# Negated scores copied to SBUF with their minimum, and one exponential per tile of keys

## The diff under test

VectorE now multiplies each chunk of scores by -1, writes it to the SBUF tile E and takes its minimum in the same instruction; after the fourth chunk of a tile it takes the minimum over the four. TensorE may reuse the score buffer once that copy is done. ScalarE runs one exponential over all 4096 columns of a tile, in place in E, with scale -1 and the tile's minimum as bias, and its running sum is the denominator. The steps that rescale chunks are gone. GpSimd computes the reciprocal (a power of -1) and a weight per row instead of one per chunk. The places of some weighted sums (units) in TensorE's order are moved.

```diff
...
                 if due(n - 1 if at_start else n - 2):
-                    pe.wait_ge(exp_done, n - 1 if at_start else n - 2)
+                    pe.wait_ge(chunk_copied, n - 1 if at_start else n - 2)
...
-            UNITS = {6: (1, 2), 11: (3, 5, 6)}
-            LATE_UNITS = {0: (7, 9), 3: (10, 11)}
+            UNITS = {6: (1, 2), 7: (3,), 11: (5, 6, 7)}
+            LATE_UNITS = {0: (9, 10), 3: (11,)}
...
-            def exp_chunk(i, first, slot, b, bset):
-                j, ch = slot // NCHUNK, slot % NCHUNK
-                if ch == 0:
-                    last_use = TILES * i + first + j - (5 if isinstance(b, int) and b > 0 else 6)
-                    if due(last_use + 1):
-                        act.wait_ge(r_tile_done, last_use + 1)
-                    if not isinstance(b, int):
-                        act.wait_ge(pool_steps, POOL_STEPS * i + 3 * (b - 3) + j + 1)
-                    elif b == 0 and due(i):
-                        act.wait_ge(pool_steps, POOL_STEPS * i - 2 + j)
-                    elif b == 2 and j == 2 and due(i):
-                        act.wait_ge(pool_steps, POOL_STEPS * i)
-                act.wait_ge(max_ready, SLOTS * i + NCHUNK * first + slot + 1)
-                nc.scalar.activation(E[bset][j][:, ch * CHUNK:(ch + 1) * CHUNK].rearrange("p (h n) -> p h n", h=2),
-                                     S[score_buffer(first, slot)][:, :, :], ACT.Exp, bias=nmax[bset][:, j, ch:ch + 1],
-                                     accum_out=zc[bset][:, j, ch:ch + 1]).then_inc(exp_done, 1)
-            def exp_maxima(B, tiles, bset):
-                act.wait_ge(dmax_ready, B + 1)
-                nc.scalar.activation(emax[bset][:, 0:tiles, :], dmax[bset][:, 0:tiles, :], ACT.Exp).then_inc(emax_ready, 1)
+            def exp_tile(n, j, bset):
+                act.wait_ge(row_min_ready, n + 1)
+                nc.scalar.activation(E[bset][j][:, :], E[bset][j][:, :], ACT.Exp, bias=row_min[bset][:, j:j + 1], scale=-1.0,
+                                     accum_out=zsum[bset][:, j:j + 1]).then_inc(exp_done, 1)
...
                     for h in range(ROUND):
-                        b = len(HEAD) + ROUND * it + h
                         bset = set_of(parity, len(HEAD) + h)
                         for slot in range(NCHUNK * 3):
-                            if att:
-                                exp_chunk(i, BODY_FIRST + 3 * ROUND * it + 3 * h, slot, b, bset)
                             if att and slot == 0:
-                                exp_maxima(batch_index(i, b) - 1, 3, 1 - bset)
+                                exp_tile(TILES * i + BODY_FIRST + 3 * ROUND * it + 3 * h - 1, 2, 1 - bset)
+                            if att and slot in (3, 7):
+                                exp_tile(TILES * i + BODY_FIRST + 3 * ROUND * it + 3 * h + slot // NCHUNK, slot // NCHUNK, bset)
...
-            def chunk_max(i, first, slot, bset):
+            def copy_chunk(i, first, slot, b, bset):
+                j, ch = slot // NCHUNK, slot % NCHUNK
+                if ch == 0:
+                    last_use = TILES * i + first + j - (5 if isinstance(b, int) and b > 0 else 6)
+                    if isinstance(b, int) and (b, j) == (2, 2):
+                        last_use = TILES * i - 4
+                    if due(last_use + 1):
+                        dve.wait_ge(r_tile_done, last_use + 1)
+                    if not isinstance(b, int):
+                        dve.wait_ge(pool_steps, POOL_STEPS * i + 3 * (b - 3) + j + 1)
+                    elif b == 0 and due(i):
+                        dve.wait_ge(pool_steps, POOL_STEPS * i - 2 + j)
+                    elif b == 2 and j == 2 and due(i):
+                        dve.wait_ge(pool_steps, POOL_STEPS * i)
                 n = SLOTS * i + NCHUNK * first + slot + 1
                 dve.wait_ge(scores_ready, n)
-                dve.tensor_reduce(nmax[bset][:, slot // NCHUNK, slot % NCHUNK:slot % NCHUNK + 1],
-                                  S[score_buffer(first, slot)][:, :, :], AX.XY, ALU.max, negate=True).then_inc(max_ready, 1)
-                return n
-            def all_max(done, tiles, bset):
-                dve.wait_ge(max_ready, done)
-                dve.tensor_reduce(nall[bset][:, 0:tiles], nmax[bset][:, 0:tiles, :], AX.X, ALU.min).then_inc(nall_ready, 1)
-            def max_differences(B, tiles, bset):
-                dve.wait_ge(nall_ready, B + 1)
-                dve.tensor_tensor(dmax[bset][:, 0:tiles, :], nall[bset][:, 0:tiles].unsqueeze(2).to_broadcast([P, tiles, NCHUNK]),
-                                  nmax[bset][:, 0:tiles, :], ALU.subtract).then_inc(dmax_ready, 1)
-            def weighted_sums(B, tiles, bset):
-                dve.wait_ge(emax_ready, B + 1)
-                dve.tensor_tensor(zz[bset][:, 0:tiles, :], zc[bset][:, 0:tiles, :], emax[bset][:, 0:tiles, :], ALU.mult).then_inc(zz_ready, 1)
-            def denominators(B, tiles, bset):
-                dve.wait_ge(zz_ready, B + 1)
-                dve.tensor_reduce(zsum[bset][:, 0:tiles], zz[bset][:, 0:tiles, :], AX.X, ALU.add).then_inc(zsum_ready, 1)
-                dve.wait_ge(zsum_ready, B + 1)
-                dve.reciprocal(rz[bset][:, 0:tiles], zsum[bset][:, 0:tiles]).then_inc(rz_ready, 1)
+                dve.tensor_scalar(E[bset][j][:, ch * CHUNK:(ch + 1) * CHUNK].rearrange("p (h n) -> p h n", h=2),
+                                  S[score_buffer(first, slot)][:, :, :], -1.0, None, ALU.mult, ALU.min,
+                                  accum_out=chunk_min[bset][:, j, ch:ch + 1]).then_inc(chunk_copied, 1)
+                if ch == NCHUNK - 1:
+                    dve.wait_ge(chunk_copied, n)
+                    dve.tensor_reduce(row_min[bset][:, j:j + 1], chunk_min[bset][:, j, :], AX.X, ALU.min).then_inc(row_min_ready, 1)
...
             def weights(B, first, tiles, bset):
-                pool.wait_ge(rz_ready, B + 1)
+                pool.wait_ge(exp_done, first + tiles)
                 if due(first - 3):
                     pool.wait_ge(r_tile_done, first - 3)
-                pool.tensor_tensor(wsum[bset][:, 0:tiles, :, DH:2 * DH],
-                                   emax[bset][:, 0:tiles, :].unsqueeze(3).to_broadcast([P, tiles, NCHUNK, DH]),
-                                   rz[bset][:, 0:tiles].unsqueeze(2).unsqueeze(3).to_broadcast([P, tiles, NCHUNK, DH]),
-                                   ALU.mult).then_inc(wsum_ready, 1)
+                pool.tensor_tensor(rz[bset][:, 0:tiles], zsum[bset][:, 0:tiles], minus_one[:, 0:tiles], ALU.pow).then_inc(rz_ready, 1)
+                pool.wait_ge(rz_ready, B + 1)
+                on_its_own(pool, B + 1)
+                pool.tensor_copy(wsum[bset][:, 0:tiles, DH:2 * DH],
+                                 rz[bset][:, 0:tiles].unsqueeze(2).to_broadcast([P, tiles, DH])).then_inc(wsum_ready, 1)
...
                 step = POOL_STEPS * i + 3 + n
                 part = E[bset][j][:, 0:2 * QUARTER].rearrange("p (c g e r) -> p c g e r", c=2, g=2, e=2)[:, :, :, 0, :]
-                weight = wsum[bset][:, j, 0:2, DH].unsqueeze(2).unsqueeze(3).to_broadcast([P, 2, 2, ROWS])
                 sums = pool_sum[:, :].rearrange("p (c g r) -> p c g r", c=2, g=2)
                 if j == 0:
-                    pool.wait_ge(wsum_ready, B + 1)
-                pool.tensor_tensor(part, part, weight, ALU.mult).then_inc(pool_scaled, 1)
+                    pool.wait_ge(rz_ready, B + 1)
+                    on_its_own(pool, B + 1)
+                pool.tensor_scalar(part, part, rz[bset][:, j:j + 1], 1.0, ALU.mult, ALU.mult).then_inc(pool_scaled, 1)
...
```

More of the change, by code:

```diff
@@ L106, in adaln_layer @@
         kT = [sb(f"kT{s}", [P, POS], BF16) for s in range(2)]
-        wsum = [sb(f"wsum{s}", [P, 3, NCHUNK, 3 * DH]) for s in range(2)]
+        wsum = [sb(f"wsum{s}", [P, 3, 3 * DH]) for s in range(2)]
         pool_sum = sb("pool_sum", [P, QUARTER])
@@ L137, in adaln_layer @@
         b1_c = sb("b1_c", [P, NE, NF])
[L139 to L144, removed]
+        chunk_min = [sb(f"chunk_min{s}", [P, 3, NCHUNK]) for s in range(2)]
+        row_min = [sb(f"row_min{s}", [P, 3]) for s in range(2)]
         zsum = [sb(f"zsum{s}", [P, 3]) for s in range(2)]
         rz = [sb(f"rz{s}", [P, 3]) for s in range(2)]
+        minus_one = sb("minus_one", [P, 3])
         ln = {n: (sb(f"st_{n}", [P, 2, 6]), sb(f"mv_{n}", [P, 2, 2]), sb(f"ve_{n}", [P, 2]), sb(f"rs_{n}", [P, 2]))
@@ L194, in adaln_layer @@
         mod_ready, mod_link, rows_ready = sem("mod_ready"), sem("mod_link"), sem("rows_ready")
-        scores_ready, max_ready, exp_done = sem("scores_ready"), sem("max_ready"), sem("exp_done")
-        nall_ready, dmax_ready, emax_ready, zz_ready = sem("nall_ready"), sem("dmax_ready"), sem("emax_ready"), sem("zz_ready")
-        zsum_ready, rz_ready, wsum_ready = sem("zsum_ready"), sem("rz_ready"), sem("wsum_ready")
+        scores_ready, chunk_copied, row_min_ready = sem("scores_ready"), sem("chunk_copied"), sem("row_min_ready")
```

(36 more changed lines are left out.)

## The computation

```python
Q = Q.reshape(N, heads, L, dh)      # N 2, heads 16, L 4096, dh 16
K = K.reshape(N, heads, L, dh)
V = V.reshape(N, heads, L, dh)
scores = jnp.einsum('neax,nebx->neab', Q * scale, K * scale)
A = jax.nn.softmax(scores, axis=2)
Out = jnp.einsum('neab,neax->neax', A, V)
```

## Where the time went without the edit

| | |
|---|---|
| time, median of 3 | 6566.88 us |
| span of the profiled execution | 6559.5 us |
| TensorE busy | 5856.1 us (89%) |
| VectorE busy | 5891.4 us (90%) |
| ScalarE busy | 5335.8 us (81%) |
| GpSimd busy | 4162.4 us (63%) |
| granted TensorE clock | full speed or next to it in 39 of 40 slices |

### One profiled run, no edit

How to read it: one execution, slowest core, us unless ns; L and a number is a source line. 1 busy time by engine, 2 the same in 40 slices (tenths; PEclk the granted TensorE clock), 3 DMA queues, 4 the chain that set the end, 5 groups by cost and what they waited for, 6 DMA issues and landing times.

```text
span 6559.5 us, 136744 instructions
## 1 busy us (share of the span) xinstructions
PE 5856.1 (89%) x44257; PEld 3178.8 (48%) x45016; DVE 5891.4 (90%) x7382; ACT 5335.8 (81%) x10018; POOL 4162.4 (63%) x2637
## 2 busy tenths in 40 slices
PE   4799989999899999999999899998989999899996
PEld 1255444455444554444555444554445544455544
DVE  4999989999899999999999899999999999999993
ACT  3888888888888888888888888888888888888882
POOL 2676666666666766666766666766666666667662
PEclk7999999999999999999999999999999999999999
DMA  4123333133332133332233331333331333322312
GB/s 66 15 61 65 65 59 65 51 68 63 62 62 58 56 73 59 63 62 55 62 66 64 62 61 53 68 65 62 62 62 49 73 60 62 62 58 59 68 46 63
DMA packets 428817, 395.22 MB, mean 60 GB/s; under 512 B 25016, under 2 KB 362560, under 8 KB 428352
## 3 DMA queue, kind: packets, MB, share of 16 engines
q1 hardware_dynamic: 428352, 389.27, 28.3%
HBM read 355.64 MB, written 33.55 MB: 59 GB/s over the span
## 4 chain that ended last, share of the span: by engine, by line
PE 49%; issue 18%; DVE 15%; DMA 7%; SPq 5%; ACT 3%; POOL 2%; DVEq 1%; ACTq 0%; POOLq 0%
PE S L462 16%; PE M L449 12%; PE R L476 10%; PE M L439 10%; DVE nmax L692 9%; DMA w1s<-in_L_ffn_W 5%; SPq L324 4%; ACT E L588 2%; DVE y L806 2%; DVE dmax L704 1%; DMA k_dram<-kparts 1%; PE M L390 1%; POOL wsum L912 0%; POOL kparts L982 0%; SPq L329 0%
## 5 line engine op out<-in xcount | busy, mean ns | idle before, releaser
L692 DVE TENSOR_REDUCE nmax<-S 128x1 f32<-128x1024 f32 x4096 | 4955.2, 1220 | 471.3 <-PE S L462 366.7
L588 ACT ACTIVATE E<-S,nmax 128x1024 f32<-128x1024 f32 x4096 | 4550.4, 1125 | 887.8 <-DVE nmax L692 815.5
L462 PE MATMUL S<-qT,kT 128*128 128x512 bf16 x7433 | 2296.7, 385 | 383.9 <-ACT E L588 191.8
L935 POOL TENSOR_TENSOR pool_sum<-pool_sum,E 128x1024 f32<-128x1024 f32 x768 | 1809.1, 2356 | 129.8 <-POOL E L932 129.8
L476 PE MATMUL R<-E,wsum 128*32 128x256 f32 x26624 | 1762.4, 388 | 64.9 <-POOL wsum L912 64.7
L932 POOL TENSOR_TENSOR E<-E,wsum 128x1024 f32<-128x1024 f32 x768 | 1456.9, 1897 | 20.0
L462 PEld LDWEIGHTS S<-qT,kT 128*128 128x128 bf16 (+1 forms) x8192 | 630.4, 98 | 1429.7 <-issue 668.4
L476 PEld LDWEIGHTS R<-E,wsum 128*32 128x32 f32 x26624 | 720.6, 110 | 1031.5 <-issue 606.5
L912 POOL TENSOR_TENSOR wsum<-emax,rz 128x192 f32<-128x192 f32 (+1 forms) x352 | 174.7, 496 | 1639.8 <-DVE rz L717 1639.8
L439 PE MATMUL M<-h2T,w1s 128*128 128x256 f32 x4096 | 1101.1, 393 | 100.2 <-DMA w1s<-in_L_ffn_W 79.1
L449 PE MATMUL M<-w2s,hid 128*128 128x256 f32 x4096 | 1048.1, 379 | 8.2 <-ACT hid L640 8.2
(11 more groups left out here) (114 smaller groups left out, 2093.4 us busy)
## 6 DMA issues: line engine op xcount, KB each, us to landing
w1s<-in_L_ffn_W SPq DMA_DIRECT2D x256, 512.0 KB, 3.5
w2s<-in_L_ffn_W SPq DMA_DIRECT2D x256, 512.0 KB, 3.7
qT<-q_dram SPq DMA_DIRECT2D x256, 128.0 KB, 9.3
kT<-k_dram SPq DMA_DIRECT2D x256, 128.0 KB, 10.0
q_dram<-qparts SPq DMA_DIRECT2D x32, 384.0 KB, 2.6
k_dram<-kparts SPq DMA_DIRECT2D x32, 384.0 KB, 2.6
xin<-in_L_attn_X_embed SPq DMA_DIRECT2D x33, 256.0 KB, 12.3
x<-in_L_attn_X_embed SPq DMA_DIRECT2D x32, 256.0 KB, 4.0
```

The source lines that it names most:

```text
L462: last = pe.matmul(S[score_buffer(first, slot)][:, h, :], kT[parity][:, tile_cols(tile)], qT[parity][:, q0:q0 + 512], start=True, stop=True)
L588: nc.scalar.activation(E[bset][j][:, ch * CHUNK:(ch + 1) * CHUNK].rearrange("p (h n) -> p h n", h=2), S[score_buffer(first, slot)][:, :, : ...
L692: dve.tensor_reduce(nmax[bset][:, slot // NCHUNK, slot % NCHUNK:slot % NCHUNK + 1], S[score_buffer(first, slot)][:, :, :], AX.XY, ALU.max, ...
L935: pool.tensor_tensor(sums, sums, part, ALU.add).then_inc(pool_steps, 1)
```

## Forecast, written ahead of the run

TensorE (about 17.2 us) and VectorE (about 17.4 us) alternate in bounding a body batch; gains of 0 to 100 us in body batches and 30 to 100 us at block heads, about 115 us off 6567, gave 6450 us, range 6270 to 6680.

## On the chip

Change in run time: +1.0%.

The kernel after takes 6634.85 us (median of 4 runs, 6626.89 to 6652.35) against 6564.29 us before: a ratio of 1.0105, 95% interval 1.0087 to 1.0123. It is 1% slower. The profiled execution, the slowest of the four, spans 6650.6 us.

A forecast was written before the change was run, and what follows sets the result against it.

The forecast's parts named there:

- the sum over the batches: Whole kernel: 0 to 100 us over 256 body batches plus 30 to 100 us over 32 block heads, together about 115 us.
- The copy with its minimum costs 1.22 us plus 0.05 to 0.15 us of read-out: VectorE, each chunk of scores: the copy costs what the maximum did, 1.22 us; reading out the minimum may add 0.05 to 0.15.
- The strongest way to slower: VectorE: the minimum's readout costs 0.2 us per chunk without overlap, about 800 us, time about 6760 us; slower by over 0.2%: 0.25.
- A long exponential costs under 4.5 us and ScalarE stays below the others: ScalarE, each batch: three long exponentials, each under four times 1.13 us, keep it below TensorE and VectorE.
- TensorE may wait some tenths of a microsecond per batch for the experts' activations: TensorE, experts: long exponentials stand in front of the activations, so it may wait some tenths of a microsecond per batch.
- Body batches gain 0 to 0.4 us each, 0 to 100 us in all: Body batches: VectorE then needs 16.5 to 17.5 us; each batch gains 0 to 0.4 us, 0 to 100 us over 256.
- The head gains 1 to 3 us a block, as ScalarE no longer frees the score buffers: Batches at a block's head, where ScalarE's other work held up the buffers: 1 to 3 us a block, 30 to 100 us.

## Afterwards

### Why the prediction was wrong

The prediction was 6450 us, 115 us faster than before; the kernel became 71 us slower. The main cause of the measured outcome is one wait in each block of 256 tokens, for the weights of the second expert: its mean grew from 2.6 to 4.3 us, and in 25 blocks instead of 12 TensorE's products behind it then began slowly, most often at half speed with a granted clock of 0.50. The batch with this wait grew from 20.95 to 24.11 us, more than the whole block's 2.80 us. With the q and k loads moved out of the way of those weights in both kernels, they took 6447.9 us with the change and 6475.7 us without it: the loss was gone and the change a gain of 0.4%. That 6447.9 us is close to the 6450 us predicted is chance: the forecast was 115 us for the change alone, and with the wait gone the change is worth 28 us.

The step that failed is the sum over the batches: it counted all eight body batches alike, at a gain of 0 to 0.4 us each, added the head's gain on top, and put the wait for the second expert's weights at nothing, although that wait took 79.1 us in the kernel before. The runs showed 3.16 us more in the second body batch, 1.51 us more in the first, next to nothing in the other six, and 1.51 us less in the head.

- *The copy with its minimum costs 1.22 us plus 0.05 to 0.15 us of read-out.* Right: 1222 ns and an instruction of 83 ns. The Trainium skill has an output of the accumulator as two instructions (VectorE: DVE Perf Modes, Two Vector instructions with no wait between them), and the trace agrees. The strongest way to slower, a read-out of 0.2 us, did not come; it was slower another way.
- *A long exponential costs under 4.5 us and ScalarE stays below the others.* Right: 3.71 us, ScalarE 67% busy.
- *TensorE may wait some tenths of a microsecond per batch for the experts' activations.* Right as a size: 75.8 us in 250 waits, 0.3 us each; cutting the exponentials in two took 0.34 us off each batch.
- *Body batches gain 0 to 0.4 us each, 0 to 100 us in all.* This step failed. In six of the eight the gain was at the bottom of its range: 107.69 against 108.05 us, 0.06 us each. VectorE's slot 0 lost its blocked difference (2.7 to 1.2 us), but slot 7 grew from 1.3 to 2.4 us and slot 11 from 2.3 to 2.8 us, because TensorE had no slack to hand over: in body batches 3 to 7 it was busy 17.1 us of 17.7 us before, and 17.35 us of 17.6 us after, with one more switch to the weighted sums. In the first body batch there was no blocked difference to take out: GpSimd is idle at its start, the difference took 0.16 us and slot 0 as a whole 1.22 us before. So this batch grew by 1.5 us. In the second the transfers were not looked at, and it grew by 3.2 us.
- *The head gains 1 to 3 us a block, as ScalarE no longer frees the score buffers.* Right as a local size: 53.84 to 52.33 us. But the first body batch gave it back, and, what counted more, the second expert's start is set by another chain: high parts, GpSimd, ScalarE's middle parts, low parts, DRAM, sixteen loads, then weights. Its ScalarE step started 41.9 us into the block in both kernels; after the change it stood behind an exponential of 3.71 us. So the head's gain was lost here: TensorE was done with the first expert's weights 1.5 us earlier, but the next weights landed 1.3 us later. With that step alone put ahead of the exponential, the changed kernel took 6518.5 us, 116 us less.

What stays open: from the middle parts on, both kernels have the same work, yet after the change the first q and k load was issued 0.25 us later, the last 0.4 us later, the weights 0.8 us later, and the weights landed 1.3 us later. That the DMA engines were busy throughout this stretch is seen; why it ran slower in them was not tested. No run takes away the drop of the clock and keeps the wait; the 0.9 us a block put down to it is an estimate from the granted clock in the traces. And the moved weighted sums were not run apart from the rest of the change: with the exponentials cut in two, slot 7 of a body batch still took 2.06 us against 1.3 us before.

### What to carry to other kernels

Merging short instructions of an in-order engine into a long one takes slack from all that stands behind it in that queue; look for the step that feeds a DMA and put it ahead of the long one, as one moved line was worth 116 us here. Then look at what the moved step now runs beside: here it cost 2.1 us a block, in VectorE steps that came to lie beside GpSimd's. Before counting a saving times the number of batches, lay the batches out by length: the one that was 20.95 us among others of 17.7 us before the change already told where the next delay would be charged. And when two engines are both near full, relief of one shows up as its idle time: even with the wait for the weights gone from both kernels, VectorE's wait for scores was 443 us with the change and 285 us without it.

### What the hardware showed that was not expected

- A difference of 12 columns on VectorE, all of it in SBUF, took 1265 ns on the mean: 161 ns in the first body batch, at whose start GpSimd is idle, and 1.4 to 1.7 us in the later ones, where GpSimd is adding up its share of E and the difference ends with GpSimd's instruction (30 ns apart in the median), though nothing in the program ties them. With the middle parts of q and k one slot earlier, two steps of 128x128 elements that came to run beside GpSimd's low parts went from 292 ns each to 956 and 1086 ns. The copy of the scores, from PSUM to SBUF, took 1191 to 1227 ns in all 4096 cases, beside GpSimd's work or not.
- DMA issues themselves can stretch. SyncE's issues of q and k loads, kernel after, took three times as long at the end of sixteen in a row as at first, which holds up whatever stands behind them; issued four at a time, they stayed near 0.45 to 0.55 us:

```profile
3350.37 0.45 SPq L320 DMA_DIRECT2D kT<-k_dram  x1
...
3355.12 1.43 SPq L320 DMA_DIRECT2D qT<-q_dram  x1
3356.60 1.33 SPq L320 DMA_DIRECT2D kT<-k_dram  x1
```
- GpSimd multiplies by a value per partition in 1118 ns (TENSOR_SCALAR) where the multiplication by a broadcast tensor took 1897 ns for the same 1024 columns; its three reciprocals per partition, as a power of -1, cost 864 ns, where VectorE's took 176 ns.
